# A chunked recurrence: new order of the work between chunks, idle products on TensorE, and zero given as a number to ScalarE

## The edit

Activations without a bias get the number 0.0 instead of a column of zeros in memory. In the head, TensorE does both halves of the cross products and the spreading of the reciprocals ahead of the products with the values, then both of these, then the others. VectorE's work is reordered and its waits placed one by one; the mean `x10[:, 9:10]` is taken earlier, the sum of the weights `wown` is formed ahead of the last `X2`. TensorE also gets products whose results nobody reads (`heat_pe`): two ahead of the expansion, and 3, 3, 3 and 1 among the eight products for the next chunk.

```diff
@@ -210,7 +210,7 @@
         def act(e, out, in_, f, scale=1.0, bias=None, **kw):
             if f == ACT.Copy:
                 return e.activation(out, in_, f, scale=scale, **kw)
-            return e.activation(out, in_, f, bias=K("zero")[0:out.shape[0], :] if bias is None else bias,
+            return e.activation(out, in_, f, bias=0.0 if bias is None else bias,
                                 scale=scale, **kw)
 
         def tt(e, out, a, b, op):
@@ -737,6 +737,7 @@
         C2 = small(16).rearrange("p (t x) -> p t x", x=2)
         one8r = small(8)
         rp8, Rc, Wst, tmp8 = small(8), small(8), small(8), small(8)
+        heat_w, heat_x = K("colr", 0, 64).bitcast(BF16), K("colr", 0, 192).bitcast(BF16)
         corr = PS[:, 4, 0:256].rearrange("p (k n) -> p k n", k=2)
         ORDER = (0, 2, 4, 6, 1, 3, 5, 7)
         s_rt = [sem(f"d_rt{i}") for i in range(RTB)]
@@ -788,6 +789,10 @@
                 e.wait_ge(*sc_scl(8 * (c - 1) + 2 * k + 2))
                 mm(e, PS[:, (2, 3, 5, 6)[k], 0:256], K("ident"), U[:, 256 * k:256 * k + 256], start=False, stop=True).then_inc(sc_sum.sem, 1)
 
+        def heat_pe(e, n):
+            for _ in range(n):
+                mm(e, PS[:, 1, 128:512], heat_w, heat_x)
+
         def scan_pe(e):
             cross_pe(e, 1)
             for c in range(NC):
@@ -798,15 +803,18 @@
                     e.wait_ge(*sc_wc(c))
                     mm(e, PS[:, 1, 0:128], wc.broadcast_to((128, 128)), XMK[c % 2][:, 256:384], start=False, stop=True).then_inc(sc_p0.sem, 1)
                     mm(e, PS[:, 2, 256:384], vw, XMK[c % 2][:, 128:256], start=True, stop=False)
+                    mm(e, PS[:, 2, 256:384], wc.broadcast_to((128, 128)), XMK[c % 2][:, 384:512], start=False, stop=True).then_inc(sc_p0e.sem, 1)
+                    if c > 1:
+                        e.wait_ge(*sc_base(c - 1))
+                    rescale_pe(e, c)
                     e.wait_ge(*sc_pT(2 * c - 1))
                     mm(e, PS[:, 5, 0:128], pT0, cv(VT, c)).then_inc(sc_p1.sem, 1)
-                    mm(e, PS[:, 2, 256:384], wc.broadcast_to((128, 128)), XMK[c % 2][:, 384:512], start=False, stop=True).then_inc(sc_p0e.sem, 1)
+                    e.wait_ge(*sc_pT(2 * c))
+                    mm(e, PS[:, 6, 0:128], pT1, cv(VT, c)).then_inc(sc_p3.sem, 1)
                     mm(e, PS[:, 3, 257:258], pT0, K("one")[:, 0:1])
                     e.wait_ge(*sc_sq(c))
                     mm(e, PS[:, 3, 256:257], sqp, K("one")[:, 0:1]).then_inc(sc_p2.sem, 1)
-                    e.wait_ge(*sc_pT(2 * c))
-                    mm(e, PS[:, 6, 0:128], pT1, cv(VT, c)).then_inc(sc_p3.sem, 1)
-                    rescale_pe(e, c)
+                    heat_pe(e, 2)
                     e.wait_ge(*sc_ex(c))
                     mm(e, PS[:, 7, 0:96], K("blk"), ex).then_inc(sc_exp.sem, 1)
                     update_pe(e, c)
@@ -818,7 +826,10 @@
                         if a % 2 == 0:
                             e.wait_ge(*sc_new(4 * (c - 1) + a // 2 + 1))
                         p = mm(e, corr[:, :, 16 * a:16 * a + 16], Mst[:, a, :], tok(c + 1, 16 * a, 16 * a + 16), start=(a == 0), stop=(a == 7))
-                    p.then_inc(sc_next.sem, 1)
+                        if a == 7:
+                            p.then_inc(sc_next.sem, 1)
+                        if a % 2:
+                            heat_pe(e, 1 if a == 7 else 3)
             rescale_pe(e, NC)
             update_pe(e, NC)
 
@@ -885,9 +896,9 @@
             e.wait_ge(*sc_new(4 * (c - 1)))
             stt(e, Mst[:, a, :], Mst[:, a, :], Rc[:, a:a + 1], moved(a), MU, AD).then_inc(sc_m.sem, 1)
 
-        def weights_dve(e, dn, c):
-
-            ttr(e, tmp8, Wst, one8_, wown).then_inc(dv, 1); e.wait_ge(dv, dn.up())
+        def weights_dve(e, dn, c, n_w):
+
+            e.wait_ge(dv, n_w)
             ts(e, vw, VTOK[:, c - 1, :], wown, None, MU).then_inc(sc_vw.sem, 1)
             tt(e, wc, wown, CN[:, c - 1:c], MU).then_inc(sc_wc.sem, 1)
 
@@ -899,14 +910,18 @@
             e.wait_ge(*sc_vw(c))
             ts(e, vwr, vw, rR, None, MU).then_inc(sc_vwr.sem, 1)
 
-        def tail_dve(e, dn, c):
+        def root_dve(e, dn, c):
 
             e.wait_ge(*sc_r(8 * c))
-            e.reciprocal(rR, Pv).then_inc(dv, 1); e.wait_ge(dv, dn.up())
+            e.reciprocal(rR, Pv).then_inc(dv, 1)
+            return dn.up()
+
+        def spans_dve(e, c, n_r):
+
+            e.wait_ge(dv, n_r)
             if c > 1:
                 e.wait_ge(*sc_rc(c - 1))
             ts(e, rp8, K("pairm"), rR, None, MU).then_inc(sc_rp.sem, 1)
-            tt(e, rr, rR, rR, MU).then_inc(dv, 1); dn.up()
 
         def added_dve(e, c, k, dst, src, done):
 
@@ -914,35 +929,48 @@
             if c == 1:
                 cp(e, dst, src).then_inc(sc_pT.sem, 1)
             else:
-                e.wait_ge(*sc_base(c - 1))
+                if k == 0:
+                    e.wait_ge(*sc_base(c - 1))
                 tt(e, dst, BASE[:, 128 * k:128 * k + 128], src, AD).then_inc(sc_pT.sem, 1)
 
         def head_dve(e, dn, c):
-            tail_dve(e, dn, c)
-            ts(e, one8r, one8_, rR, 2.0, MU, MU).then_inc(dv, 1); e.wait_ge(dv, dn.up())
-            tt(e, qv, qv, rr, MU).then_inc(dv, 1); e.wait_ge(dv, dn.up())
-            ts(e, CE[:, 0:1], qv, 1e-5, None, AD).then_inc(dv, 1); dn.up()
+            T_ = RT[c % RTB]
+            e.wait_ge(s_rt[c % RTB], 16 * (c // RTB) + 16)
+            cp(e, C2[:, :, 0], T_[:, :, 81]).then_inc(dv, 1); dn.up()
+            n_r = root_dve(e, dn, c)
+            n_C = pairs_dve(e, dn, T_)
+            spans_dve(e, c, n_r)
             added_dve(e, c, 0, pT0, PS[:, 1, 0:128], sc_p0)
+            owns_dve(e, dn, T_, n_C)
+            added_dve(e, c, 1, pT1, PS[:, 2, 256:384], sc_p0e)
+            tt(e, rr, rR, rR, MU).then_inc(dv, 1); n_rr = dn.up()
+            ts(e, one8r, one8_, rR, 2.0, MU, MU).then_inc(dv, 1); dn.up()
             scaled_dve(e, dn, c)
-            pairs_dve(e, dn, c)
             e.wait_ge(*sc_p1(c))
             tt(e, mk.rearrange("p (b s) -> p b s", b=NB), PS[:, 5, 0:128].rearrange("p (b s) -> p b s", b=NB),
                K("hid").rearrange("p (b s) -> p b s", s=1).broadcast_to((128, NB, C)), MU).then_inc(dv, 1); n_m = dn.up()
-            added_dve(e, c, 1, pT1, PS[:, 2, 256:384], sc_p0e)
+            e.wait_ge(*sc_p3(c))
+            e.tensor_tensor_reduce(mk2, PS[:, 6, 0:128], K("ident"), 1.0 / 8192, 0.0, MU, AD, x10[:, 9:10]).then_inc(dv, 1); dn.up()
             e.wait_ge(dv, n_m)
-            red(e, pv, mk.rearrange("p (b s) -> p s b", b=NB)).then_inc(dv, 1); e.wait_ge(dv, dn.up())
+            red(e, pv, mk.rearrange("p (b s) -> p s b", b=NB)).then_inc(dv, 1); n_p = dn.up()
+            e.wait_ge(dv, n_rr)
+            tt(e, qv, qv, rr, MU).then_inc(dv, 1); n_q = dn.up()
+            e.wait_ge(*sc_p2(c))
+            tt(e, rr, rr, PS[:, 3, 256:257], MU).then_inc(dv, 1); n_s = dn.up()
+            e.wait_ge(dv, n_p)
             tt(e, x10[:, 0:8], G3[:, 0, c, :], pv, MU).then_inc(dv, 1); n_L = dn.up()
             ttr(e, tmp8, pv, one8_, x10[:, 8:9]).then_inc(dv, 1); dn.up()
             e.wait_ge(dv, n_L)
-            e.wait_ge(*sc_p2(c))
-            stt(e, x10[:, 0:8], NBt[:, c, :], PS[:, 3, 257:258], x10[:, 0:8], MU, AD).then_inc(dv, 1); dn.up()
-            e.wait_ge(*sc_p3(c))
-            e.tensor_tensor_reduce(mk2, PS[:, 6, 0:128], K("ident"), 1.0 / 8192, 0.0, MU, AD, x10[:, 9:10]).then_inc(dv, 1); dn.up()
-            tt(e, rr, rr, PS[:, 3, 256:257], MU).then_inc(dv, 1); e.wait_ge(dv, dn.up())
-            ts(e, ex3[:, :, 11], one8_, rr, None, MU).then_inc(dv, 1); e.wait_ge(dv, dn.up())
+            stt(e, x10[:, 0:8], NBt[:, c, :], PS[:, 3, 257:258], x10[:, 0:8], MU, AD).then_inc(dv, 1); n_x = dn.up()
+            e.wait_ge(dv, n_s)
+            ts(e, ex3[:, :, 11], one8_, rr, None, MU).then_inc(dv, 1); n_f = dn.up()
+            e.wait_ge(dv, n_f)
             tt(e, ex3[:, :, 0:10], *outer(one8r, 8, x10, 10), MU).then_inc(sc_ex.sem, 1)
+            e.wait_ge(dv, n_q)
+            ts(e, CE[:, 0:1], qv, 1e-5, None, AD).then_inc(dv, 1); n_c = dn.up()
             if c + 1 < NC:
                 cross_dve(e, c + 1)
+            e.wait_ge(dv, n_c)
             e.wait_ge(*sc_exp(c))
 
         def cross_dve(e, c):
@@ -950,14 +978,16 @@
             tt(e, XMK[c % 2].rearrange("p (k n) -> p k n", k=4), PS[:, 0, :].rearrange("p (k n) -> p k n", k=4),
                K("blk").rearrange("p (k n) -> p k n", k=1).broadcast_to((128, 4, 128)), MU).then_inc(sc_xm.sem, 1)
 
-        def pairs_dve(e, dn, c):
-
-            T_ = RT[c % RTB]
-            e.wait_ge(s_rt[c % RTB], 16 * (c // RTB) + 16)
-            cp(e, C2[:, :, 0], T_[:, :, 81]).then_inc(dv, 1); dn.up()
-            tt(e, C2[:, 0:7, 1], T_[:, 1:8, 80], T_[:, 0:7, 81], MU).then_inc(dv, 1); e.wait_ge(dv, dn.up())
+        def pairs_dve(e, dn, T_):
+
+            tt(e, C2[:, 0:7, 1], T_[:, 1:8, 80], T_[:, 0:7, 81], MU).then_inc(dv, 1)
+            return dn.up()
+
```

(23 more changed lines are left out.)

## What the kernel has to compute

```python
k = _phi(x_norm @ Wk.T); v = x_norm @ Wv.T
def step(M, kv):
    k_t, v_t = kv
    v_pred = jnp.einsum('bf,bfd->bd', k_t, M)
    surprise = jnp.linalg.norm(v_t - v_pred, axis=-1, keepdims=True)
    M = M + eta_c[None, :, None] * surprise[:, :, None] * (k_t[:, :, None] * v_t[:, None, :])
    return (_ln2(M), None)          # subtract the mean of M, divide by its deviation
M, _ = jax.lax.scan(step, M0, (kT, vT))
out = x + (q @ M) @ Wout.T
```

## The kernel as it stood

| | us |
|---|---|
| median of 3 runs (2185.29 to 2207.11) | 2185.57 |
| the profiled execution: its time | 2182.52 |
| the profiled execution: its span | 2180.7 |
| TensorE busy | 1881.7 (86%) |
| VectorE busy | 1336.4 (61%) |
| ScalarE busy | 1036.3 (48%) |
| GpSimd busy | 319.3 (15%) |

### Its profile

How to read it: one execution, slowest core, us unless ns; L and a number is a source line. 1 busy time by engine, 2 the same in 40 slices (tenths; PEclk the granted TensorE clock), 3 DMA queues, 4 the chain that set the end, 5 groups by cost and what they waited for, 6 DMA issues and landing times.

```text
span 2180.7 us, 35340 instructions
## 1 busy us (share of the span) xinstructions
PE 1881.7 (86%) x12022; PEld 1283.0 (59%) x12022; DVE 1336.4 (61%) x4960; ACT 1036.3 (48%) x2490; POOL 319.3 (15%) x455
## 2 busy tenths in 40 slices
PE   6888588788888799999999888898999966999788
PEld 4465466676766567886555776655454453963333
DVE  3687888888888644676333385634121343569886
ACT  2433566566666433333444323364354324537777
POOL 0000000000000000330000002001416006406642
PEclk9989667767667568998999657897999978989999
DMA  2000200000000000000000200002103201625662
GB/s 115 1 13 14 56 20 20 26 20 20 26 20 20 35 1 1 3 3 2 0 1 37 70 13 1 1 1 94 32 8 29 86 35 61 103 68 90 104 107 41
DMA packets 93282, 76.09 MB, mean 35 GB/s; under 512 B 22320, under 2 KB 85168, under 8 KB 92336
## 3 DMA queue, kind: packets, MB, share of 16 engines
q1 hardware_dynamic: 85424, 65.31, 12.9%
q0 software_dynamic: 7680, 8.53, 2.2%
HBM read 48.86 MB, written 23.51 MB: 33 GB/s over the span
## 4 chain that ended last, share of the span: by engine, by line
PE 58%; ACT 15%; DVE 15%; DMA 4%; issue 3%; SPq 3%; POOL 1%; PEld 0%; DVEq 0%; PEldq 0%; ACTq 0%; POOLq 0%
PE ps L204 54%; ACT sm L213 7%; ACT big L213 5%; DMA d_pt<-big 3%; DVE sm L225 3%; DVE big L217 3%; PE ps L208 2%; DVE big L231 2%; PE ps L2465 2%; ACT big L212 2%; SPq L2552 1%; SPq L866 1%; DVE big L225 1%; DVE tmp L221 1%; DVE sm L221 1%
## 5 line engine op out<-in xcount | busy, mean ns | idle before, releaser
L204 PE MATMUL ps<-big,mw 128*128 128x512 f32 (+3 forms) x476 | 236.8, 594 | 13.3 <-DVEq L252 5.6
L213 ACT ACTIVATE tmp<-ps,bi 128x512 f32<-128x512 f32 (+1 forms) x226 | 153.8, 683 | 185.0 <-PE ps L204 183.6
L213 ACT ACTIVATE sm<-sm 128x1 f32<-128x1 f32 x512 | 173.8, 339 | 80.4 <-DVE sm L225 77.9
L213 ACT ACTIVATE big<-ps,co 128x512 f32<-128x512 f32 (+1 forms) x296 | 173.8, 648 | 54.7 <-PE ps L204 53.2
L204 PE MATMUL ps<-big,co 128*128 128x256 f32 (+1 forms) x360 | 172.4, 618 | 26.0 <-DMA bi<-bia 12.3
L204 PE MATMUL ps<-ke,big 32*128 32x128 f32 (+2 forms) x1632 | 148.7, 290 | 48.4 <-ACT big L212 47.8
L204 PEld LDWEIGHTS ps<-ke,big 32*128 32x128 f32 (+2 forms) x1632 | 128.8, 190 | 71.7 <-ACT big L212 57.4
L231 DVE TENSOR_REDUCE big<-ps 128x2 f32<-128x512 f32 x256 | 160.1, 673 | 16.8 <-PE ps L204 16.8
L204 PE MATMUL ps<-ke 48*128 48x256 bf16 (+4 forms) x638 | 127.0, 314 | 33.2 <-DVE big L217 16.7
L204 PE MATMUL ps<-big,tmp 128*32 128x256 f32 (+2 forms) x1180 | 132.8, 412 | 19.9 <-DVE tmp L221 15.0
L217 POOL TENSOR_TENSOR big<-big,co 128x512 f32<-128x512 f32 x32 | 40.1, 1275 | 728.4 <-ACT big L212 728.4
(11 more groups left out here) (254 smaller groups left out, 3838.8 us busy)
## 6 DMA issues: line engine op xcount, KB each, us to landing
mw<-d_tab SPq DMA_DIRECT2D x32, 328.0 KB, 3.5
mw<-m SPq DMA_DIRECT2D x2, 4096.0 KB, 12.6
d_pt<-big SPq DMA_DIRECT2D x32, 192.0 KB, 5.5
ke<-d_pt SPq DMA_DIRECT2D x72, 64.0 KB
big<-d_pt SPq DMA_DIRECT2D x72, 64.0 KB
mw<-d_pt SPq DMA_DIRECT2D x48, 64.0 KB
d_xs<-big SPq DMA_DIRECT2D x1, 2560.0 KB, 15.3
big<-d_xs SPq DMA_DIRECT2D x5, 512.0 KB, 6.5
```

Source lines behind the costliest of these rows:

```text
L204: return e.matmul(out, lhsT, rhs, start=start, stop=stop)
L213: return e.activation(out, in_, f, bias=K("zero")[0:out.shape[0], :] if bias is None else bias, scale=scale, **kw)
```

## Measured

Run time went down by 2.1%.

The changed kernel takes 2137.68 us (median of 10 runs, 2122.89 to 2147.38) against 2182.75 us for the kernel before beside it (10 runs): ratio 0.9793, 95% interval 0.9761 to 0.9824. That is 45 us less; 2143 us, range 2112 to 2172, was predicted.

A forecast was written before the change was run, and what follows sets the result against it. The prediction took VectorE's own work to bound the head. About 1.2 us a head, 37 us in all, with perhaps 5 us for the clock and 2 us for zero as a number, gave 2143 us, range 2112 to 2172.

The forecast's parts named there:

- Where it acts: In the recurrence, only the head between two chunks can move, 31 times; the steps between ScalarE and VectorE stay.
- VectorE's waits of 0.28, 0.23 and 0.23 us: In the head, VectorE idles for products asked for just before being read; the new order fills this, 0.74 us a head.
- The clock, expected to rise and priced at 5 us: Idle products fill the thin stretch ahead of the head, so the head runs mostly at the higher level; perhaps 5 us.
- The order, priced at 1.2 us a head or 37 us: Sum in the head: 0.3 + 0.74 + 0.3 - 0.15, about 1.2 us a head, 37 us in all.
- gaps between dependent operations: In VectorE's work in the head, the new order removes about 0.3 us of dependent gaps, an estimate.
- The 0.3 us by which ScalarE held the next square root: At the head's end, ScalarE's rescalings end after VectorE's minimum; `rescale_pe` ahead of the pT products saves about 0.3 us.
- Zero as a number, 2 us: Zero as a number shortens ScalarE's activations, which seldom set the end; counted as 2 us.
- The weight sum ahead of the last X2, 0.15 us: The weight sum now stands ahead of the last X2, a cost of some 0.15 us a head.
- The wide mask on the path: In the head, bounded by VectorE's own work, the wide mask of 512 columns is newly on the path; no size given.
- The other side, slower by 0.5 us a head with the clock left at 0.50: Head: products queue and the earlier weight sum delays the root, 0.5 us a head, 2201 us; slower by over 1%: 0.06.

## Looking back

### Why the total was right and its parts were not

**The main cause is TensorE's clock in the recurrence, not the order.** Four kernels, all but the first with zero as a number, one profiled execution each, recurrence (31 chunks) in us:

| | no idle products | idle products |
|---|---|---|
| old order | 505.7 (kernel before) | 476.8 |
| new order | 493.5 | 463.9 (kernel after) |

In the new order the idle products take off 29.6 us of the 41.8; with the idle products in place the order takes off 12.9. In whole times these two are 27.7 us (2165.37 to 2137.68) and 10.1 (2147.78 to 2137.68). The two steps away from the kernel before, 28.9 and 12.2 us, each hold zero as a number as well (its part is 11.7 us at most, as worked out below). No run has the old order with the number and without idle products, so that part isn't measured, and that 28.9 and 12.2 nearly add up to 41.8 shows nothing.

That the clock does it, and not the idle products as such, shows inside single kernels, where order and number are the same. A chunk with its head at 1.00 lasted 15.20 us against 16.38 at 0.50 in the kernel before, and 14.69 and 14.89 against 16.15 in the new order without idle products. Narrowed from 384 to 16 columns, the same twelve products left the clock at 0.73 and the recurrence at 490.7 us.

- *Where it acts.* The prediction put the change in the work between two chunks, with the steps unmoved. Right: 41.8 of 50.4 us lie in the recurrence, and a step keeps its 1.27 us in both chains of waits.
- *VectorE's waits of 0.28, 0.23 and 0.23 us, credited to the new order.* This step failed. With the new order and no idle products the clock stayed at 0.70, and VectorE waited 16.3 us over some 22 chunks ahead of `pT0` and `pT1`, 0.74 us a chunk: the same wait in another place. With the idle products and no line moved, its waits for TensorE fell to 0.6 us over 23 chunks. The prediction took the higher clock for what lets the new order work; the clock was enough without that order.
- *The clock, expected to rise and priced at 5 us.* The rise was right (0.69 to 0.95 between 300 and 640 us), the price far too low: 29.6 us in the new order. The reason lies in the head, where about ten products in a row between the last weights and the expansion run at half speed: from the last weights (`vw`) to VectorE's minimum, which starts the next chunk, the kernel before took 6.58 us at 0.50 and 5.36 in its one head at 1.00.
- *The order, priced at 1.2 us a head or 37 us.* Mis-sized threefold: with the idle products in place it measures 12.9 us, about 0.4 us a head. From the last weights to the minimum VectorE takes 4.91 us instead of 5.31 at full clock. In one head of each, its 31 operations add up to nearly the same (6.78 and 6.85 us) but overlap more, so that it is busy for 4.58 us instead of 5.00. This fits the gaps between dependent operations, which the prediction estimated at 0.3 us.
- *The 0.3 us by which ScalarE held the next square root, to be won by spreading the reciprocals earlier.* The delay was real: in all 31 heads of the kernel before the rescalings ended 0.37 to 0.42 us behind VectorE's minimum. But at full clock the earlier spreading wasn't needed: put back to its late place, a chunk lasted 14.65 us against 14.67, as five rescalings took 1.57 us instead of 2.03.
- *Zero as a number, 2 us, as activations seldom set the end.* This reading missed too: in the old order the rescalings set it in every head, and the number and the earlier spreading claim the same 0.37 us. What the number is worth there stays open; the delays of the 31 heads add up to 11.7 us, which is the most that it could be (an estimate). In the new order it isn't resolved: with the column put back the recurrence lasted 465.2 us, and whole times scatter over more than the difference.
- *The weight sum ahead of the last X2, 0.15 us.* Its sign was right: from the start of one square root to the next it is 0.67 us instead of 0.58.
- *The wide mask on the path.* Right: 0.51 us of the chain of waits.
- *The other side, slower by 0.5 us a head with the clock left at 0.50.* With the clock left there, order and number together were still 0.6% faster. The danger was real in another form: see the last section.

That the total came out is in good part luck: the order was put some 24 us too high (37 against 12.9) and the clock some 25 us too low (5 against 29.6). It is not all luck, as both terms were claims on the same waits, which did go: 0.74 us in 31 heads are 23 us, booked under the order and freed by the clock. The lone chunk of the kernel before, 15.20 us with its head at 1.00 against 16.38, stood in the trace and would have priced the clock at 1.2 us a head.

An activation of 128x128 in the recurrence took 0.48 us with the column and 0.39 with the number. The Trainium skill, "ScalarE: Activation LUTs", section "What ACT_TABLE_LOAD costs", gives about 93 ns for each operand read through a pointer; the rows agree (480 and 388 ns).

### What to carry to other kernels

Where a chain between engines passes through a run of small products, look up the granted clock in just that stretch and find a pass that ran at the other level: the difference between the two is the price of the clock, before anything is reordered. If the clock falls in a stretch of few small products ahead, added products there (here ten of 384 columns a chunk) may be worth more than a new order; then test order and clock apart, since both can claim the same waits, and give the kernel that you compare with every side change too: here zero as a number was missing from it. Zero bias as a number is shorter for ScalarE, but helps only where ScalarE ends the wait.

### What the runs showed of the hardware

The clock fell in this kernel while TensorE was far from idle: 0.63 us busy of 1.30 ahead of the head, in products of 32 columns. Between 300 and 640 us it was 0.70 in the new order with no added products, 0.73 with twelve of 16 columns a chunk, 0.87 with ten of 384 columns and 0.95 with twelve. The Trainium skill, "TensorE: Matmul & The Clock Gate", section "HAM oscillation — how this bites in real kernels", describes a loop that starts every pass at the lower clock because TensorE waited for DMA. The trace agrees on the pattern, with 30 of 31 heads of the kernel before at least partly at 0.50, but not on the cause: past the first chunk TensorE never waited longer than 0.96 us there.

Idle products turn into a load when the clock falls all the same. The chunk at 574.5 us of the changed kernel, timeline:

```profile
574.16 1.15 PE L204 MATMUL ps<-co 128*128 128x384 bf16 x3
...
575.11 0.90 PE L204 MATMUL ps<-ke,big 128*128 128x32 f32 x4
...
576.04 0.38 ACT L212 ACTIVATE big<-ps 128x256 f32<-128x256 f32 x1 [1.58 <-PE ps L204]
...
577.22 0.29 DVE L217 TENSOR_TENSOR mw<-big,ps 128x128 f32<-128x128 f32 x1 [2.29 <-PE ps L204]
```

At 0.50 three of them take 1.15 us (0.65 at 1.00, in the same place of a chunk at 498.41 us), the products for the next chunk queue up behind them, and VectorE waits 2.29 us for `pT0`. The chunk lasted 17.69 us, 1.5 us more than chunks of the same order at that clock without idle products (16.15 us). Past the first chunk, one chunk of 17.6 to 17.7 us stands in each of three other kernels with products of 384 columns, and none above 16.60 us in those with none or with 16 columns.
